# Wide attention: the values' bias moved into the output bias, and the values copied out of PSUM by ScalarE

## The diff under test

The values go to SBUF without their bias, in a plain copy by ScalarE in place of the addition on VectorE. The bias of all heads is loaded once, as a column for each group. After the first sample's wide attention TensorE multiplies it with the output weights (8 matmuls of 256 columns, each with one bias column broadcast over 128), and VectorE adds the result to the output bias in SBUF, where all four samples use it. The bias load of each group goes, and the semaphore that counts a group's loads counts 32 instead of 48. On ScalarE the copy stands behind the row of ticks and before the exponential of unit 0.

```diff
-        bv_bc = sb("bv_bc", [P, P])
+        bv_c = sb("bv_c", [P, 8])
...
-        N_WLD = 16 * 12
+        N_WLD = 16 * 13
...
+            def value_bias():
+                pe.wait_ge(a1["wo"], 16)
+                for g in range(8):
+                    mm = pe.matmul(pV[:, 0:D], bv_c[:, g:g + 1].to_broadcast([P, P]), wo1[:, g, :],
+                                   start=(g == 0), stop=(g == 7))
+                mm.then_inc(a1["vb"], 1)
...
                 wide(b, at)
+                if b == 0:
+                    value_bias()
                 project(b, oall_w, 8, wo1, a1)
...
+                (bv_c[:, :], bv[1]),
...
-                sp.dma_start(bv_bc[:, :], bv[1][g].partition_broadcast(P)).then_inc(a1["w"], 16)
...
                     at("wide", g * 17)
+                    act.wait_ge(s["pj"], G * 3 + 3)
+                    act.activation(vs[:, :, :].rearrange("p t n -> p (t n)"), pA[0][:, :], ACT.Copy)\
+                       .then_inc(s["ev"], 1)
                     exponential(G, 0)
...
             def project_wide(b):
-
+                if b == 0:
+                    v.wait_ge(a1["vb"], 1)
+                    ch.need(ch.mark(v.tensor_tensor(bo_bc[:, 1, :], bo_bc[:, 1, :], pV[:, 0:D], ALU.add)))
...
                     at("wide", g * 17)
-                    v.wait_ge(s["w"], (G + 1) * 48)
-                    v.wait_ge(s["pj"], G * 3 + 3)
-                    v.tensor_tensor(vs[:, :, :], pA[0][:, :].rearrange("p (t n) -> p t n", n=P),
-                                    bv_bc[:, :].unsqueeze(1).to_broadcast([P, NT, P]), ALU.add).then_inc(s["ev"], 1)
                     rowmax(G, 0)
                     rowmax(G, 1)
...
-        "bv1": np.ascontiguousarray(slots(bqkv[2], 64)),
+        "bv1": np.ascontiguousarray(slots(bqkv[2], 64).T),
```

More of the change, by code:

```diff
@@ L377, in build @@
         f0 = {k: sem(f"f0_{k}") for k in ("w", "lg", "le", "nm", "se", "g", "y", "yb", "yc", "x")}
-        a1 = {k: sem(f"a1_{k}") for k in ("w", "bs", "pj", "eqk", "ev", "s", "mx", "e", "ri", "nm", "wo", "y", "x")}
+        a1 = {k: sem(f"a1_{k}") for k in ("w", "bs", "pj", "eqk", "ev", "s", "mx", "e", "ri", "nm", "wo", "y", "x", "vb")}
         a2 = {k: sem(f"a2_{k}") for k in ("d0", "st1", "st2", "st3", "on", "sm", "mt", "mh", "mf", "md", "pv", "o", "sd", "ri", "bc",
@@ L619, in wide @@
                         pe.wait_ge(s["e"], G * 16)
-                    pe.wait_ge(s["w"], (G + 1) * 48)
+                    pe.wait_ge(s["w"], (G + 1) * 32)
                     for w in range(2):
@@ L1221, in wide @@
                     G = b * 8 + g
-                    act.wait_ge(s["w"], (G + 1) * 48)
+                    act.wait_ge(s["w"], (G + 1) * 32)
                     act.mul(bq_s[:, :], bqk_sb[:, 0:1], 0.125).then_inc(s["bs"], 1)
```

## The computation

```python
def _L1_attn_ref(x, W_qkv, b_qkv, W_out, b_out):
    qkv = x @ W_qkv + b_qkv
    qkv = qkv.reshape(B, S, 3 * NUM_HEADS, HEAD_SIZE)
    Q, K, V = qkv[:, :, :16, :], qkv[:, :, 16:32, :], qkv[:, :, 32:, :]
    scores = jnp.einsum('bqhi,bkhi->bhqk', Q, K) / jnp.sqrt(jnp.float32(HEAD_SIZE))
    scores = scores + jnp.triu(jnp.full((S, S), -10000.0), k=1)
    probs = jax.nn.softmax(scores, axis=-1)
    vals = jnp.einsum('bkhi,bhqk->bqhi', V, probs)
    return vals.reshape(B, S, NUM_HEADS * HEAD_SIZE) @ W_out + b_out
```

## Baseline

| what | value |
|---|---|
| time, median of 3 runs | 5887.12 us (5883.22 to 5887.49) |
| span of the profiled execution | 5888.3 us |
| TensorE (PE) matmuls busy | 4488.0 us, 76% |
| VectorE (DVE) busy | 4093.8 us, 70% |
| ScalarE (ACT) busy | 2749.0 us, 47% |
| GpSimd (POOL) busy | 1902.6 us, 32% |
| last sample's window 4960 to 5400 us: PE, DVE, ACT busy | 417.49, 138.42, 225.22 us of 440 |
| second sample's window 2120 to 2600 us: PE, DVE, ACT busy | 412.27, 360.94, 236.26 us of 480 |

### Its profile

How to read it: one execution, slowest core, us unless ns; L and a number is a source line. 1 busy time by engine, 2 the same in 40 slices (tenths; PEclk the granted TensorE clock), 3 DMA queues, 4 the chain that set the end, 5 groups by cost and what they waited for, 6 DMA issues and landing times. The chain is left out here.

```text
span 5888.3 us, 83300 instructions
## 1 busy us (share of the span) xinstructions
PE 4488.0 (76%) x30341; PEld 2880.0 (49%) x30341; DVE 4093.8 (70%) x8423; ACT 2749.0 (47%) x6039; POOL 1902.6 (32%) x1563
## 2 busy tenths in 40 slices
PE   4444468988777678988777678998877686999776
PEld 2333345666434454666533454666533453666334
DVE  6999957888787646888788646888788656223630
ACT  2344424766244533666445351666445350554333
POOL 2555512444323421444333430444333431000001
PEclk7665579999888789999879788999988797999888
DMA  3000000000301120000111121000031101000312
GB/s 125 11 11 21 6 22 25 18 13 15 58 12 64 48 97 22 13 13 24 41 29 35 69 68 58 13 13 13 15 57 37 69 31 48 17 10 10 63 64 71
DMA packets 113332, 213.58 MB, mean 36 GB/s; under 512 B 25728, under 2 KB 70632, under 8 KB 109552
## 3 DMA queue, kind: packets, MB, share of 16 engines
q1 hardware_dynamic: 104736, 190.94, 11.7%
q0 software_dynamic: 6144, 16.79, 0.9%
q10 hardware_dynamic: 2048, 0.53, 0.0%
HBM read 154.38 MB, written 49.73 MB: 35 GB/s over the span
## 5 line engine op out<-in xcount | busy, mean ns | idle before, releaser
L1525 DVE MAX8 vals<-work 128x8 f32<-128x128 f32 (+7 forms) x1536 | 1081.1, 744 | 0.2
L1914 POOL TENSOR_SCALAR keep<-ssb,vals 128x128 bf16<-128x128 f32 (+7 forms) x512 | 875.2, 1721 | 0.0
L474 PE MATMUL ring<-ident,pr 128*128 128x128 f32 x2304 | 486.4, 331 | 450.8 <-POOL pr L1919 382.4
L1539 DVE MATCH_REPLACE8 work<-vals,work 128x128 f32<-128x128 f32 (+7 forms) x1024 | 751.1, 740 | 0.0
L1901 POOL TENSOR_TENSOR pool_step<-ones 128x2 f32<-128x2 f32 x256 | 49.6, 194 | 2124.7 <-DVE vals L1525 2123.9
L579 PE MATMUL pA<-SC 128*128 128x512 f32 (+3 forms) x1536 | 607.9, 505 | 66.4 <-DVE SC L1687 33.5
L1919 POOL TENSOR_TENSOR pr<-keep,pr 128x128 f32<-128x128 bf16 (+7 forms) x512 | 647.3, 1285 | 0.0
L474 PEld LDWEIGHTS ring<-ident,pr 128*128 128x128 f32 x2304 | 330.2, 169 | 606.3 <-POOL pr L1919 406.6
L1525 DVE MAX8 vals<-ssb 128x8 f32<-128x128 f32 (+7 forms) x512 | 363.3, 751 | 319.3 <-ACT ssb L1135 301.6
L1147 ACT ACTIVATE prT<-ring 128x512 f32<-128x512 f32 (+1 forms) x768 | 381.9, 500 | 387.8 <-PE ring L474 386.2
L1673 DVE TENSOR_REDUCE nmax<-pA 128x1 f32<-128x512 f32 (+7 forms) x512 | 384.1, 750 | 251.5 <-PE pA L580 250.6
(11 more groups left out here) (232 smaller groups left out, 8213.7 us busy)
## 6 DMA issues: line engine op xcount, KB each, us to landing
SC<-in_w SPq DMA_DIRECT2D x64, 512.0 KB, 7.1
stage<-parts SPq DMA_DIRECT2D x384, 64.0 KB, 2.4
parts<-SC SPq DMA_DIRECT2D x72, 256.0 KB, 2.8
SC<-parts SPq DMA_DIRECT2D x144, 128.0 KB, 7.7
SC<-in_wqkv SPq DMA_DIRECT2D x32, 384.0 KB, 2.9
rows_out<-SC SPq DMA_DIRECT2D x92, 128.0 KB, 1.7
SC<-rows_in SPq DMA_DIRECT2D x20, 512.0 KB, 3.9
SC<-in_ffn_we SPq DMA_DIRECT2D x4, 2048.0 KB, 10.3
```

What stands on the lines that cost most here:

```text
L474: mm = pe.transpose(r[:, blk % 4 * P:blk % 4 * P + P], pr0[:, p % 2, blk * P:blk * P + P], ident[:, :])
L1525: m = v.max(vals0[:, y, i, 8 * n:8 * n + 8], src[:, lo:hi])
L1539: done[i] = cht.mark(v.match_replace(out=work0[:, lo:hi], in_to_replace=vals0[:, y, i, 8 * n:8 * n + 8], in_values=src[:, lo:hi], imm_valu ...
L1914: pool.tensor_scalar(keep0[:, lo:hi], ssb0[:, p % 2, lo:hi], vals0[:, p % 2, i, TOPK - 1:TOPK], None, ALU.is_ge).then_inc(s["k"], 1)
```

## Expected

TensorE was taken to set the pace in the wide attention. 11 us saved, something more from VectorE's freed time, less 2 to 5 us for late ScalarE and 3 us for matmuls: net about 8, so 5879 us, range 5867 to 5888.

## Timing with the edit

The kernel needs nearly the same time, 0.27% more.

| kernel | median | range | ratio to before (95% interval) |
|---|---|---|---|
| before | 5887.96 us (8 runs) | 5882.78 to 5892.18 | |
| after | 5906.02 us (8 runs) | 5894.77 to 5912.64 | 1.0027 (1.0017 to 1.0038) |

The change made the kernel slower by 0.27%, 18 us. The profiled execution of the changed kernel took 5894.77 us and is the fastest of the eight, at a mean granted TensorE clock of 0.867 (the share of full speed that TensorE was allowed); the six executions over 5900 us had 0.863 or 0.864.

A forecast was written before the change was run, and what follows sets the result against it.

The forecast's parts named there:

- the seams: Wide attention, once per head group: TensorE stands still until the values leave pA0; 0.34 us saved each, 32 times, 11 us.
- the eight matmuls: Before the first sample's projection, once: eight 256-column matmuls of about 0.39 us each, costing 3 us.
- The saving of a seam: Wide attention: second unit's scores start 0.11 us sooner and the 0.23 us wait behind them closes; 0.34 us per head group.
- a second wait of 0.23 us: TensorE idle after the second unit's scores, as the first exponential starts late; would close with the exponential half a microsecond sooner.
- The late ScalarE: Wide attention: ScalarE still copies top-k scores when values are ready, copy ends 1.24 us later; a few such cost 2 to 5 us.
- VectorE's relief: Wide attention: VectorE's freed 1.2 us gains something more where it is late; mean wait 1.05 us against the usual 0.90.
- The forecast's way to slower: First three samples: ScalarE behind top-k copies, 24 times nearly 1.2 us later, plus 3 us of matmuls, about 5915 us; given little.

## Review

### Why the prediction was wrong

The forecast was 5879 us (5867 to 5888), most likely within 0.2% of the kernel before; the kernel went from 5887.96 to 5906.02 us. It rested on the seams: the one place in each of the 32 head groups where TensorE waits until the values are out of PSUM, before the second unit's scores may go there.

**The main cause.** The change saves what it was meant to save, and more stretches at half clock (1.2 for 2.4 GHz) on TensorE take back more. In the second sample's wide attention the same matmuls keep TensorE busy 490.2 us instead of 483.0. TensorE's short waits in the wide attention are followed now by full clock, now by half clock, depending on when they fall. The change moved them: the same 1.99 us wait has a granted clock of 1.00 behind it in the kernel before and 0.50 in the changed one, and five transposes take 1.27 us for 0.72. In the third sample of the changed kernel itself it has 1.00 behind it again. In this way the wide attention of the first three samples took 544.2, 544.3 and 542.8 us for 540.8 to 540.9, though a group without half clock saves 0.7 us. An untouched stage shows it too: in the narrow attention of the third sample 88 matmul records keep TensorE busy 7.37 us at a clock of 0.63, for 5.98 at 0.85. That it is the clock is shown by a kernel with constant matmuls put into six such waits a sample: more work for TensorE, the wide attention 534 to 537 us, the median 5888.39 us, 5 us under the kernel before timed beside it. That small shifts do such things by themselves is shown by the kernel before with a single matmul more in each of three samples: 1.3 us of delay, 10.4 us more time. The step of the prediction that failed is the silent one under its sum: that everything but the seams and the eight matmuls keeps its length.

**The saving of a seam: right in kind, too small.** It was put at 0.34 us: the second unit's scores 0.11 us sooner, and a second wait of 0.23 us closed. In the last sample, which has no top-k work beside it, a group went from 50.77 us to 50.05, 0.72. ScalarE's plain copy took 1.02 us, not the 1.115 of its pass with a bias, and TensorE's wait for it fell by 0.28 us, from 0.90 to 0.62. And closing the second wait was priced at the 0.23 us that its row showed; the two starts around it came together by 0.40 us (0.59 for 0.99). The rows overlap: the second unit's matmul ends at 5133.11 in them, and the next starts at 5133.00.

**The late ScalarE: found, priced too low.** The prediction saw in one seam that ScalarE still copies top-k scores when the values are ready, put the delay at 1.24 us and all such seams at 2 to 5 us. It is one seam in each of the first three samples, in group 4 (the fifth of the sample's eight head groups). TensorE waits 1.93 us there instead of 0.90, near the forecast; but then its scores run at half clock, 3.07 us for 1.77, and the group takes 79.8 us for 76.8. With VectorE copying in that group alone it is 76.7 us, and the kernel, at 5897.79 us, 4 us over the kernel before beside it instead of 18.

**The eight matmuls: 3 us forecast, 3.5 measured.** They take 6.0 us, since TensorE comes to them from a wait and mostly at half clock (mean 0.60), but part of that the projection's first row had to bear before. That the sum came near is luck: 0.39 us was the mean of one record, and each of these matmuls has two, which overlap; at full clock twelve such records, six matmuls, take 2.75 us, 0.46 us each.

**VectorE's relief: worth little.** VectorE was late in the seam of group 1, in the first three samples; there the second scores wait 0.99 us for 2.51. Without half clock that group takes 67.4 us for 68.5, 0.4 us more of a gain than elsewhere. In the changed kernel's first two samples a stretch of half clock later in the group (68.9 us) ate it.

**The forecast's way to slower was another one.** It named a late ScalarE at most seams, 5915 us. The time came near it, the mechanism did not: ScalarE is clearly late at one seam in eight of the first three samples.

**How far the 18 us are accounted for.** The profiled execution, the fastest, has a span 4.7 us over before. From the stage lengths: 1.4 us ahead of the first wide attention, the wide attention 3.4 + 3.4 + 1.9 in three samples and −5.7 in the last, 3.5 for the matmuls, 2.8 + 3.0 in the narrow scores of the first and third sample, 2.2 in the last sample between its wide attention and its narrow scores, and 11 us less in the experts of the second and third. The other 13 us, up to the median, are not traced in this kernel. The gains in the experts are missing in a kernel with four matmuls more at the start and nearly the median of the changed one (5907.66 us): there the second sample's experts take 289.9 us at a mean clock of 0.83, for 285.2 at 0.86. The changed kernel's slower executions had a mean clock of 0.863 to 0.864 for the fastest one's 0.867, which fits, but none of them was traced, and the mean clock of a whole execution is a weak guide: with the copy back on VectorE one at 0.867 took 5921.97 us.

The Trainium skill, in "TensorE: Matmul & The Clock Gate", Part 1, says that a clock gate before the array has two states, and that it is set by how busy the engine has been of late. The traces agree: the clock behind a wait stands at 1.00 or 0.50, and the stretches of 0.50 that were looked at in the wide attention come behind waits of 1.6 to 3.8 us. The same part of the Trainium skill says that what watches the engine runs free of the kernel's start. By that rule the same kernel may come out differently from run to run, and here eight executions of the changed kernel spread over 5894.77 to 5912.64 us; that this is the reason for the spread, no run here shows.

### What to carry to other kernels

Where TensorE sets the pace and has short waits (here 1.6 to 3.8 us), a saving of well under 1% must be read stage by stage, with the granted clock of each stage beside its length, before the time is credited to the change or charged to it. A small delay without any other effect is the control that says how much of a difference is only this; here one of 0.4 us a sample cost 10.4 us. And waits that cannot be removed can be filled: constant matmuls into an unused PSUM bank, shorter than the wait, brought the changed kernel from 18 us over the kernel before to 5 us under it.

### What the runs showed of the hardware

- A wait of TensorE of 1.99 us had full clock behind it in one kernel and half clock in the other, and both in one execution of the changed kernel (half in the second sample, full in the third); one of 3.51 us, at the end of the second sample's wide attention, differed too: the four transposes behind it took 0.63 us before and 1.09 us after.
- The pattern of half clock mostly repeats from sample to sample and found its way back here: after four matmuls more at the start the first sample's groups had other lengths (59.9, 67.4 and 66.5 us for 61.2, 68.9 and 65.2), but the next sample's were those of the changed kernel again (61.2, 69.0, 65.2).
- An untouched stage of 1231 matmuls took 230.6, 233.5 or 236.5 us, depending on the kernel around it, and 232.6 us at the same mean clock as the 230.6.
- VectorE's copy of 128x1024 fp32 from PSUM took 1223 ns, as long as its addition of a bias did (1222); ScalarE's plain copy took 1024.
